# Attention: the heads' result turned by DMA transposes as two fp16 terms, with a three-product output

**Profiler page.** One profiled execution on the slowest core, in us unless ns is written; L12 is line 12 of the kernel. 1 busy time (PEld: TensorE's weight loads), 2 busy tenths in 40 slices (PEclk: granted clock), 3 DMA queues, 4 the chain that ended last, 5 costly groups with the idle time before them and its releaser, 6 DMA issues. The chain is left out here.

```text
span 927.4 us, 25839 instructions
## 1 busy us (share of the span) xinstructions
PE 767.2 (83%) x7194; PEld 555.4 (60%) x7225; DVE 657.6 (71%) x2001; ACT 679.3 (73%) x1501; POOL 563.3 (61%) x670
## 2 busy tenths in 40 slices
PE   4889999107888999999999999999999776999980
PEld 4757777105555665666666666666566565667760
DVE  3858888456967777777777777777767257788873
ACT  2356777215789999999999999999999633767761
POOL 4357775221057786768676876778678625577741
PEclk9999999758989999999999999999999955999995
DMA  9111111342022132212231223213220080111115
GB/s 277 45 30 46 45 48 42 105 122 59 16 64 56 34 75 62 71 31 57 62 74 34 51 62 74 55 30 74 62 68 12 1 262 26 35 47 44 48 34 143
DMA packets 50368, 59.84 MB, mean 65 GB/s; under 512 B 8512, under 2 KB 30288, under 8 KB 50320
## 3 DMA queue, kind: packets, MB, share of 16 engines
q1 hardware_dynamic: 45328, 49.03, 20.7%
q0 software_dynamic: 4992, 10.23, 4.1%
HBM read 25.22 MB, written 8.26 MB: 36 GB/s over the span
## 5 line engine op out<-in xcount | busy, mean ns | idle before, releaser
L1061 POOL TENSOR_TENSOR at_Pl<-at_Pf,at_Ph 128x512 f16<-128x512 f32 (+3 forms) x384 | 345.3, 916 | 123.2 <-ACT at_Ph L1110 120.6
L1103 ACT ACTIVATE at_Pf<-at_bank,lnscale,at_unscale 128x512 f32<-128x512 f32 (+3 forms) x384 | 260.3, 678 | 35.3 <-PE at_bank L1226 20.9
L1110 ACT ACTIVATE at_Ph<-at_Pf 128x512 f16<-128x512 f32 (+3 forms) x384 | 199.3, 529 | 0.0
L1241 PE MATMUL at_bank<-at_V,at_Ph 128*128 (+1 forms) x1152 | 149.0, 193 | 12.6 <-POOL at_Pl L1061 10.2
L1369 DVE CUSTOM_DVE_ANT_0 at_mx_masked<-at_bank,maskrow 128x128 bf16<-128x128 f32 (+3 forms) x256 | 121.9, 486 | 49.2 <-PE at_bank L1203 47.9
L1243 PE MATMUL at_bank<-at_V,at_Ph 128*128 (+1 forms) x1152 | 145.7, 194 | 0.0
L1245 PE MATMUL at_bank<-at_V,at_Pl 128*128 (+1 forms) x1152 | 144.7, 195 | 0.0
L1218 PE MATMUL at_bank<-at_QQ,at_KK 128*128 128x512 f16 (+3 forms) x384 | 126.6, 330 | 14.8 <-ACT at_Pf L1103 14.3
L1241 PEld LDWEIGHTS at_bank<-at_V,at_Ph 128*128 128x128 f16 x1152 | 108.5, 98 | 49.4 <-POOL at_Pl L1061 25.3
L1222 PE MATMUL at_bank<-at_QM,at_KM 128*128 128x512 f16 (+3 forms) x384 | 125.5, 327 | 0.9 <-DVE at_QM L1403 0.9
L1243 PEld LDWEIGHTS at_bank<-at_V,at_Ph 128*128 128x128 f16 x1152 | 107.7, 97 | 17.0
(11 more groups left out here) (240 smaller groups left out, 1586.3 us busy)
## 6 DMA issues: line engine op xcount, KB each, us to landing
at_KK<-at_KH SPq DMA_DIRECT2D x64, 128.0 KB, 2.4
f_W<-in_L_ffn_W_dram SPq DMA_DIRECT2D x2, 2048.0 KB, 15.1
f_Yk<-y_rows SPq DMA_DIRECT2D x8, 512.0 KB, 6.1
at_QQ<-at_QH SPq DMA_DIRECT2D x32, 128.0 KB, 2.3
at_QQ<-at_QL SPq DMA_DIRECT2D x32, 128.0 KB, 2.4
at_QM<-at_QH SPq DMA_DIRECT2D x32, 128.0 KB, 2.2
at_KM<-at_KL SPq DMA_DIRECT2D x32, 128.0 KB, 2.4
xn_rows<-f_xn SPq DMA_DIRECT2D x4, 512.0 KB, 10.4
```

The costliest lines, as they stand in the source:

```text
L1061: pool.tensor_tensor(Pl[:, t % RP, 0:cols], Pf[:, t % RF, 0:cols], Ph[:, t % RP, 0:cols], ALU.subtract).then_inc(pl_done, 1)
L1103: act.activation(Pf[:, t % RF, 0:cols], ps_st[t % 2][:, o:o + cols], ACT.Exp, bias=c["lnscale"][:, 0:1], scale=unscale[:, 0:1]).then_inc(e ...
L1110: act.activation(Ph[:, (t - 1) % RP, 0:cols], Pf[:, (t - 1) % RF, 0:cols], ACT.Copy).then_inc(ph_done, 1)
L1241: pe.matmul(out, Ph[:, t % RP, b:b + P], V[:, bass.ds(at + HS, HS + 1)], start=first, stop=False, skip_group_check=True)
```

**Timings so far.**

| | us |
|---|---|
| median of 3 runs | 928.24 (927.75 to 928.64) |
| the profiled execution's own time | 929.13 |
| its span in the profile | 927.4 |
| PE busy in the span | 767.2 (83%) |
| ACT busy | 679.3 (73%) |
| DVE busy | 657.6 (71%) |
| POOL busy | 563.3 (61%) |
| a DMA copy of KK or QM, issue to landing, median | 2.4 and 2.2 |

**Task.**

```python
def attn(x, w_kv_down, w_kv_up, w_q, w_out):        # 16 heads of 64, HD = 1024
    kv = (x @ w_kv_down) @ w_kv_up
    k, v = kv[..., :HD], kv[..., HD:]
    q = x @ w_q
    ...                                              # split into heads
    att = einsum('bqhd,bkhd->bhqk', q, k) * HEAD_SIZE ** -0.5
    att = softmax(where(causal, att, -inf))
    y = einsum('bhqk,bkhd->bqhd', att, v)            # [2, 1024, 1024] once the heads are joined
    return y @ w_out                                 # [1024, 128] weights

x = x + 0.5 * ffn(layernorm(x))
x = x + attn(layernorm(x))
x = x + 0.5 * ffn(layernorm(x))
```

**Change tried.** The divided result goes on from `yp` into two fp16 tensors, `yh` and the rest `yl`. SyncE turns both by DMA transposes, two for each half, and puts them into its program between the copies for the next pair. The output weights are scaled and split into two fp16 terms once, and the output is the sum of three fp16 products, unscaled as VectorE adds it to X. TensorE's transposes and ScalarE's copies of the turned result are gone.

```diff
-            pool.tensor_scalar(wo[:, :, :], wo[:, :, :], vunscale[:, 0:1], None, ALU.mult).then_inc(wo_scaled, 1)
+            pool.tensor_scalar(wo[:, :, :], wo[:, :, :], woscale[:, 0:1], None, ALU.mult).then_inc(wo_scaled, 1)
+            pool.wait_ge(wo_scaled, 1)
+            pool.tensor_copy(wo_h[:, :, :], wo[:, :, :]).then_inc(wo_scaled, 1)
+            pool.wait_ge(wo_scaled, 2)
+            pool.tensor_tensor(wo_l[:, :, :], wo[:, :, :], wo_h[:, :, :], ALU.subtract).then_inc(wo_scaled, 1)
...
+            def turn_y(n, half):
+
+                wait(sp, o_ps, 2 * n + half - 1)
+                sp.nop(nofuse=True)
+                sp.wait_ge(y_done, 4 * n + 3 + half)
+                sp.nop(nofuse=True)
+                for dst, src in ((yhT, yh), (ylT, yl)):
+                    sp.dma_start_transpose(dst[:, half, :, :], src[:, half, :, :].rearrange("p i d -> p (i d)")).then_inc(yT_done[half], 16)
+
+            def pair(n, g, more, first=False):
+
+                if not first:
+                    turn_y(n - 1, 1)
                 build_qk(n + 1, 1 - g)
                 if more:
                     load_weights(n + 2)
-                for s in range(2):
-                    build_qm(n + 1, s)
+                build_qm(n + 1, 0)
+                turn_y(n, 0)
+                build_qm(n + 1, 1)
...
             pair(NB - 2, 0, False)
+            turn_y(NB - 2, 1)
+            turn_y(NB - 1, 0)
+            turn_y(NB - 1, 1)
...
-                if not first and t == COPY_Y_AT:
-                    copy_yT(act, n - 1, s)
...
-            elif part == 1:
-                wait(pe, yT_done, 2 * n - 3)
...
-                if not first and t + 1 == COPY_Y_AT:
-                    turn_y(pe, n - 1, s)
...
         def out_product(pe, n, half):
-            pe.wait_ge(yT_done, 2 * n + half + 1)
+            pe.wait_ge(yT_done[half], 32 * n + 32)
...
             for i in range(4):
-                last = pe.matmul(ps_pr[:, i * P:(i + 1) * P], ypT[:, half, i * P:(i + 1) * P],
-                                 wof[:, bass.ts(hp, D)], start=True, stop=True)
+                out = ps_pr[:, i * P:(i + 1) * P]
+                pe.matmul(out, yhT[:, half, i, :], wof_h[:, bass.ts(hp, D)], start=True, stop=False)
+                pe.matmul(out, yhT[:, half, i, :], wof_l[:, bass.ts(hp, D)], start=False, stop=False)
+                last = pe.matmul(out, ylT[:, half, i, :], wof_h[:, bass.ts(hp, D)], start=False, stop=True)
...
-            values(pe, NB - 1, 1, NC - 4)
-            turn_y(pe, NB - 1, 0)
-            values(pe, NB - 1, 1, NC - 3)
+            for t in range(NC - 4, NC):
+                values(pe, NB - 1, 1, t)
             out_product(pe, NB - 1, 0)
-            values(pe, NB - 1, 1, NC - 2)
-            values(pe, NB - 1, 1, NC - 1)
-            turn_y(pe, NB - 1, 1)
             out_product(pe, NB - 1, 1)
...
         def output(dve, n, s, Q):
+            dve.tensor_tensor(yp[:, 4 * Q:4 * Q + 4, own], pv[:, :, 0:HS],
+                              rden[:, Q, :].unsqueeze(2).to_broadcast([P, 4, HS]), ALU.mult).then_inc(y_full, 1)
+            dve.wait_ge(y_full, 2 * h + Q + 1)
             if s == 0:
-                wait(dve, yT_ps, 2 * n - 1 + Q)
-            dve.tensor_tensor(yp[:, 4 * Q:4 * Q + 4, s * HS:(s + 1) * HS], pv[:, :, 0:HS],
-                              rden[:, Q, :].unsqueeze(2).to_broadcast([P, 4, HS]), ALU.mult).then_inc(y_done, 1)
+                wait(dve, yT_done[Q], 32 * n)
+            dve.tensor_copy(yh[:, Q, :, own], yp[:, 4 * Q:4 * Q + 4, own]).then_inc(yh_done, 1)
+            dve.wait_ge(yh_done, 2 * h + Q + 1)
+            dve.tensor_tensor(yl[:, Q, :, own], yp[:, 4 * Q:4 * Q + 4, own], yh[:, Q, :, own],
+                              ALU.subtract).then_inc(y_done, 1)
...
-            dve.tensor_tensor(Xf[:, bass.ds(at, 512)], ps_pr[:, :], Xf[:, bass.ds(at, 512)], ALU.add).then_inc(o_done, 1)
+            dve.scalar_tensor_tensor(out=Xf[:, bass.ds(at, 512)], in0=ps_pr[:, :], scalar=ounscale[:, 0:1],
+                                     in1=Xf[:, bass.ds(at, 512)], op0=ALU.mult, op1=ALU.add).then_inc(o_done, 1)
...
+            dve.tensor_reduce(wmax[:, 4:5], wo[:, :, :].rearrange("p h d -> p (h d)"), AX.X, ALU.max,
+                              apply_absolute_value=True).then_inc(wmax_done, 1)
...
+            link(dve.tensor_scalar(wobound[:, :], wmax_all[:, 4:5], 1.0 / WOMAX, 1e-30, ALU.mult, ALU.max))
+            link(dve.reciprocal(woscale[:, :], wobound[:, :]))
+            link(dve.tensor_tensor(ounscale[:, :], vunscale[:, :], wobound[:, :], ALU.mult))
```

More of the change, by code:

```diff
@@ L816 @@
 QKMAX = 2.0 ** 10
+WOMAX = 2.0 ** 10
 SHIFT_UNIT = 2.0 ** 12
@@ L845, in attention_phase @@
         wo = sb("wo", [P, NP, D])
+        wo_h = sb("wo_h", [P, NP, D], FP16)
+        wo_l = sb("wo_l", [P, NP, D], FP16)
         wqk = sb("wqk", [P, 2, P])
@@ L849, in attention_phase @@
         V = sb("V", [P, NB * 2 * QT * VC], FP16)
-        wmax = sb("wmax", [P, 4])
-        wmax_all = sb("wmax_all", [P, 4])
+        wmax = sb("wmax", [P, 5])
+        wmax_all = sb("wmax_all", [P, 5])
+        wobound = sb("wobound", [P, 1])
+        woscale = sb("woscale", [P, 1])
+        ounscale = sb("ounscale", [P, 1])
         qkbound = sb("qkbound", [P, 2])
@@ L895, in attention_phase @@
         yp = sb("yp", [P, QT, P])
-        ypT = sb("ypT", [P, 2, 512])
+        yh = sb("yh", [P, 2, 4, P], FP16)
+        yl = sb("yl", [P, 2, 4, P], FP16)
+        yhT = sb("yhT", [P, 2, 4, P], FP16)
+        ylT = sb("ylT", [P, 2, 4, P], FP16)
         wv = yp[:, :, :].rearrange("p t d -> p (t d)")
@@ L905, in attention_phase @@
         ps_shift = ps_mx[1][0:2 * QT, 0:P]
-        ps_yT = banks[7][:, :]
-        ps_proj = (ps_pr[:, :], ps_yT)
+        ps_proj = (ps_pr[:, :], banks[7][:, :])
         w_in = sem("w_in")
@@ L954, in attention_phase @@
         y_done = sem("y_done")
-        yT_ps = sem("yT_ps")
-        yT_done = sem("yT_done")
+        y_full = sem("y_full")
+        yh_done = sem("yh_done")
+        yT_done = [sem("yT_done_a"), sem("yT_done_b")]
         o_ps = sem("o_ps")
@@ L963, in attention_phase @@
         PROJECT_AT = [3, 4, 5, 6]
-        COPY_Y_AT = 2
         OUT_AT = [8, 10]
@@ L1021, in build_qm @@
                     sp.dma_start(dst, src[own, :]).then_inc(qm_stack[s], 16)
-            def pair(n, g, more):
+            def turn_y(n, half):
[8 more added lines that the diff above has]
+                    turn_y(n - 1, 1)
                 build_qk(n + 1, 1 - g)
@@ L1041, in _ @@
             load_weights(1)
-            pair(0, 0, True)
+            pair(0, 0, True, first=True)
             with sp.Fori(0, NB // 2 - 2) as twice:
@@ L1092, in slot_scalar @@
         def slot_scalar(act, n, s, last=False):
-            first = isinstance(n, int) and n == 0
             for t in range(NC + 1):
@@ L1129, in high_part @@
                            scale=qkscale[:, part // 2:part // 2 + 1]).then_inc(high_done, 1)
-        def copy_yT(act, n, half):
-            act.wait_ge(yT_ps, 2 * n + half + 1)
-            act.activation(ypT[:, half, :], ps_yT, ACT.Copy).then_inc(yT_done, 1)
         @block.scalar
@@ L1172, in _ @@
                 slot_scalar(act, NB - 1, s, last=True)
-            for half in range(2):
-                copy_yT(act, NB - 1, half)
         def split_product(pe, out, lhs_h, lhs_l, rhs_h, rhs_l):
@@ L1267, in out_product @@
             hp = n % NP
-            wof = wo[:, :, :].rearrange("p h d -> p (h d)")
+            wof_h = wo_h[:, :, :].rearrange("p h d -> p (h d)")
+            wof_l = wo_l[:, :, :].rearrange("p h d -> p (h d)")
             for i in range(4):
-                last = pe.matmul(ps_pr[:, i * P:(i + 1) * P], ypT[:, half, i * P:(i + 1) * P],
-                                 wof[:, bass.ts(hp, D)], start=True, stop=True)
+                out = ps_pr[:, i * P:(i + 1) * P]
+                pe.matmul(out, yhT[:, half, i, :], wof_h[:, bass.ts(hp, D)], start=True, stop=False)
+                pe.matmul(out, yhT[:, half, i, :], wof_l[:, bass.ts(hp, D)], start=False, stop=False)
+                last = pe.matmul(out, ylT[:, half, i, :], wof_h[:, bass.ts(hp, D)], start=False, stop=True)
             last.then_inc(o_ps, 1)
@@ L1326, in _ @@
             pe.wait_ge(ones_done, 1)
-            pe.wait_ge(wo_scaled, 1)
+            pe.wait_ge(wo_scaled, 3)
             for s in range(2):
@@ L1378, in output @@
             pv = ps_pv[Q][:, 0:4 * (HS + 1)].rearrange("p (i v) -> p i v", v=HS + 1)
+            own = slice(s * HS, (s + 1) * HS)
             dve.reciprocal(rden[:, Q, :], pv[:, :, HS]).then_inc(y_own, 1)
             dve.wait_ge(y_own, 2 * h + Q + 1)
+            dve.tensor_tensor(yp[:, 4 * Q:4 * Q + 4, own], pv[:, :, 0:HS],
+                              rden[:, Q, :].unsqueeze(2).to_broadcast([P, 4, HS]), ALU.mult).then_inc(y_full, 1)
+            dve.wait_ge(y_full, 2 * h + Q + 1)
             if s == 0:
-                wait(dve, yT_ps, 2 * n - 1 + Q)
```

(8 more changed lines are left out.)

**Predicted.** ScalarE was taken as the tighter engine, TensorE close behind, VectorE and GpSimd with room. Sum: 928.2 - 15 (loop gain) + 4 (queue) + 2 + 1.5 (outside the loop) = 920.7; predicted 921 us, range 908 to 958.

**Outcome.** Slower: a run takes 3.4% more time than it did.

The changed kernel takes 960.48 us (median of 4 runs, 958.52 to 960.85), the kernel before 928.44 us in the same comparison: a ratio of 1.034, 95% interval 1.032 to 1.036. It is 32 us slower; the forecast was 921 us, 908 to 958. The profiled execution took 960.85 us, its span is 959.0 us.

What follows compares the result with a forecast made beforehand.

Steps and rivals of the forecast that it cites:

- within its slack: VectorE, busy 44.2 of 60 us: eight small added operations, 2.4 us per pair, would fit, though a few maxima come later.
- The eight operations: VectorE's added small operations per pair, put at about 0.3 us each beside the 424 ns of its 128x256 product.
- about 1 us of slack: DMA queue: KK copies land near 481.8 us, TensorE first reads the new operands at 482.89.
- priced like a copy: DMA queue: if a transpose issues in 0.6 us like a copy, KK lands some 1 us later.
- late keys: KK landing some 1 us later on the DMA queue costs 0.3 us per pair at most, 4 us in all.
- The strongest way to the other side: Transpose holds queue 2 us or more, KK 3 us late, TensorE stalls 2.5 us per pair: about 948 us; slower 0.42.
- 1.0 us per pair: Gain in the loop from relieving TensorE and ScalarE of some 1.2 us each per pair; 15 us over fifteen pairs.
- the 432 value products: TensorE's value products, taken to run some 0.1 us each, the basis for pricing the added fp16 matmuls.
- the 24 of a pair: TensorE's added fp16 matmuls of 128 columns per pair, estimated at 2.4 us.
- setup and tail: Outside the loop: wider maximum and three scalar steps add about 2 us, DMA transposes in the tail about 1.5 us.
- 4 us for the queue: Term for KK landing late behind the transposes: at most 0.3 us per pair, 4 us in all.

**Why the prediction failed.**

**The main cause.** The forecast was 921 us, a gain of 7; measured was a loss of 32. VectorE's added operations cost 24.0 us of it and the transposes' place on the DMA queue 16.6, while the relief of ScalarE and TensorE gave back 7.6. The step that failed is that VectorE's added work would lie "within its slack". VectorE was busy for only 74% of the loop, so the two small operations that split each result into its fp16 terms (a cast for the high part and a subtraction for the low part, behind each of four divisions per pair of heads) were counted as free. They are not. With the second half's transposes issued behind the copies of queries and keys, so that the queue holds nobody up, leaving these operations out took the kernel from 943.9 to 919.9 us, 1.50 us per pair. Put alone into the kernel before, with nothing reading what they write, they took it from 927.4 to 947.4 us. VectorE's idle time lay where it waits for TensorE, not where its results are awaited. At chunk 4 the split stands between the row maxima: TensorE's maximum products, in one program order with the scores, wait for an earlier reduction, 16 us in ten pairs instead of 4. Some of that only takes the place of TensorE's waits for ScalarE's exponentials, which fall from 9.1 to 2.3 us. At chunk 8 the split stands ahead of the addition to X, which frees the PSUM bank that the second output product is written to, 0.5 us per pair. Each place by itself costs about half: with the divided result written straight to fp16, without a low part, 10.5 us go when that is done for the second half only (chunk 4), 12.1 us when for the first half only (chunk 8).

**The size of the split.** The eight operations were put at about 0.3 us each, 2.4 us per pair. They take 469 and 425 ns on average, 3.6 us per pair. The cast is 0.29 us at its shortest and up to 0.85 in the changed kernel; the long ones end just behind an operation of GpSimd that was running when they began.

**The queue, right in kind.** The forecast said that the DMA queue had about 1 us of slack ahead of the next pair's keys, and that late keys would stop TensorE. That was right; the sizes were not. A transpose was priced like a copy, 0.6 us on the queue; it takes 1.20 to 1.26. The wait for the divided result in front of it was left out: the queue now waits until the low part is written, 1.3 us after the queries were ready. TensorE was held up for 0.8 us by late keys, not 0.3. Issuing the second half's transposes behind the copies brought 16.6 us, from 960.5 to 943.9. The strongest way to the other side that the forecast named was this one: a transpose of 2 us or more, a stall of 2.5 us per pair, 948 us. It is the right mechanism with a stall three times too long, and at the sizes measured it is about half of the loss. The two causes are not independent: without the low part, the same reordering is worth only 4.2 us (924.1 to 919.9). The split makes the divided result, and so the transposes and the keys, 0.8 us later; without it TensorE waits 0.3 us for the keys, and the clock does not fall.

**The clock, not foreseen.** In six pairs of the changed kernel the granted clock fell to the 1.2 GHz level for 3.4 us. Before these falls TensorE had been busy for 1.15 to 1.22 us out of 2. In five of the pairs it had just stood waiting for the keys; in the sixth the clock fell 1.5 us before TensorE came to them. Those pairs are 1.4 us longer (the sixth 0.8): 7.8 us in all, a quarter of the loss. With the transposes behind the copies no such stretch is left behind the first pair; with a third transpose in front of the copies every pair from the third on has one. The Trainium skill, "TensorE: Matmul & The Clock Gate", Part 1, says that the gate follows how busy TensorE has recently been; the trace agrees, with 1.22 of 2 us busy before a fall. But not every such stop is followed by a fall: in eight other pairs TensorE stopped at the keys for 0.8 to 1.1 us and the clock held.

**The gain.** Two ScalarE copies, eight fp32 transposes and the fp32 output products were forecast to bring 1.0 us per pair. Without the low part and with the transposes behind the copies, the rest of the change brings 0.67 us per pair, and the whole kernel 7.6 us (927.4 to 919.9). The direction was right. TensorE's side of the sum rested on a wrong reading: the 432 value products were said to fill 45 to 55 us of 60, 0.1 us each, but they fill 21.8 us, 0.05 us each. The twelve new output products of a half start 0.056 us apart (757.54 to 758.16), so the 24 of a pair take some 1.4 us, not 2.4. TensorE was thus relieved of about 2 us per pair, an estimate from these rows, and the gain was smaller all the same.

**Outside the loop.** 3.5 us were forecast for setup and tail. VectorE writes the shift rows into QM twice in each pair. The first of these writes comes 0.6 us earlier than before. From the last one to the end of the span it is 210.8 us instead of 209.0, with TensorE idle for 6.0 us while it waits for the last transposes. That is 1.2 us in all.

**The sum, as measured.** From the first to the last of these writes: 464.3 us before; 454.8 us without the low part and with the transposes behind the copies, so -9.5; 476.4 us with the split added, +21.6; 494.7 us with the transposes ahead of the copies, +18.3, of which 7.8 are the clock and some 10.5 the late keys. The total is +30.4, and 1.2 us outside the loop. The forecast's sum had 4 us for the queue and no term of its own for VectorE's operations or for the clock.

**What to carry to other kernels.**

A busy share is not slack. Before work is put on an engine with idle time, find which of its results another in-order engine waits for right behind that place, and which queue waits for the new result; here 3.6 us of added operations in such places cost 1.5 us on every turn. Price a new kind of instruction on a shared queue from a run before relying on 1 us of slack, and put transfers that nobody needs soon behind those that someone does. A short stall of TensorE can cost twice, as the clock may fall behind it.

**What the runs showed of the hardware.**

- A DMA transpose of a [128 x 512] fp16 tile from SBUF to SBUF held the issuing queue for 1.20 to 1.26 us and landed 2.4 to 2.5 us after its issue (medians of the high and the low part); a plain copy of as many bytes, 128 KB, held it for 0.46 to 0.60 us and landed after 2.2 to 2.4 us (medians by tile), behind transposes too. The transposes cost the queue, not the landing of the copies behind them.
- The same operation of VectorE from SBUF to SBUF took from 0.29 to 1.20 us (the cast of 128 x 256), and from 0.42 to 1.29 us (the subtraction). With both splits at chunk 8 the subtraction's median was 1.26 us and the cast's 1.02, with the splits where the change puts them 0.43 and 0.44 (400 to 700 us). The division, which reads PSUM, took 0.42 us everywhere.
- The long ones follow GpSimd. Over the pairs of the seven runs with a split, all 203 casts of more than 0.4 us ended 0.14 to 0.16 us after the end of a GpSimd operation that was running when they began, and all 58 subtractions of more than 0.5 us ended 0.28 to 0.29 us after one. When a short one began, GpSimd's running operation, if there was one, had at most 0.25 us to go (cast) or 0.10 us (subtraction). The Trainium skill, "SBUF — State Buffer", Terms, says that VectorE and GpSimd share one pair of SBUF ports, held for a full instruction; the trace agrees with it in these numbers. No run took GpSimd's work away, so the cause is not isolated by an experiment.
- In the changed kernel the granted clock fell to the 1.2 GHz level with TensorE busy for 1.15 to 1.22 of the 2 us before, and no stop of it in those pairs was longer than 0.9 us, but not in every pair: in six of the fourteen pairs behind the first with two transposes ahead of the copies, in thirteen with three (stops of 2.1 us), in none with two behind them.
